# Vision transformer block on one core: a new order of the output and down matmuls, and upper parts moved to ScalarE

## The diff under test

The output steps behind the last scores are put in another order: the transposes of pair 6 come first, the steps of tiles 0 and 1 are taken ahead of those of tiles 2 and 3, and the transposes of the new tiles 0 and 1 stand between the steps of tile 4. The down matmuls go through the blocks `f` on the outside and the tiles inside, chunk by chunk, and the last two blocks of the second chunk tile by tile. The upper parts of the second chunk's hidden numbers are made by ScalarE in place of VectorE. VectorE's lower part of tile 2 is placed ahead of the normalisation of tile 4. The amount of matmuls is unchanged.

```diff
--- before.py
+++ after.py
@@ -62,7 +62,6 @@
 RELUS = 3
 TILE_AFTER = {1: 2, 2: 3, 4: 4}
 
-DOWNS_AT = [[0, 0, 0, 0, 2, 2, 2, 2], [2, 2, 2, 2, 2, 2, 2, 2]]
 EPS = 1e-5
 SCALE = float(HEAD_DIM) ** -0.5
 HIDDEN_KEY = -1e5 / SCALE
@@ -369,11 +368,12 @@
             act.activation(hr[n % RELUS][:, 0:t1 - t0], U_BANK[n % 3][:, 0:t1 - t0], ACT.Relu,
                            bias=cols[:, 24 + f:25 + f]).then_inc(relu_done, 1)
 
-        def hidden_hi(act, f):
-
-            t0, t1, _, _ = FFN_CHUNKS[0]
-            act.wait_ge(relu_done, f + 1)
-            act.activation(h_hi[:, f, t0:t1], hr[f % RELUS][:, 0:t1 - t0], ACT.Copy).then_inc(hh_done[0], 1)
+        def hidden_hi(act, c, f):
+
+            t0, t1, _, _ = FFN_CHUNKS[c]
+            n = c * FT + f
+            act.wait_ge(relu_done, n + 1)
+            act.activation(h_hi[:, f, t0:t1], hr[n % RELUS][:, 0:t1 - t0], ACT.Copy).then_inc(hh_done[c], 1)
 
         @block.scalar
         def _(act):
@@ -472,28 +472,23 @@
 
             for i in range(2):
                 transposed_hi(act, NT + i)
+            for c in range(2):
+                for f in range(FT):
+                    relu(act, c, f)
+                    if f >= 1:
+                        hidden_hi(act, c, f - 1)
+                    if c == 0 and f in TILE_AFTER:
+                        transposed_hi(act, NT + TILE_AFTER[f])
+                hidden_hi(act, c, FT - 1)
+
+
+        def hidden_lo(dve):
+
+            t0, t1, _, _ = FFN_CHUNKS[1]
             for f in range(FT):
-                relu(act, 0, f)
-                if f >= 1:
-                    hidden_hi(act, f - 1)
-                if f in TILE_AFTER:
-                    transposed_hi(act, NT + TILE_AFTER[f])
-            hidden_hi(act, FT - 1)
-            for f in range(FT):
-                relu(act, 1, f)
-
-
-        def hidden(dve):
-
-            t0, t1, _, _ = FFN_CHUNKS[1]
-            for f in range(FT + 1):
-                if f < FT:
-                    dve.wait_ge(relu_done, FT + f + 1)
-                    dve.tensor_copy(h_hi[:, f, t0:t1], hr[(FT + f) % RELUS][:, 0:t1 - t0]).then_inc(hh_done[1], 1)
-                if f >= 1:
-                    dve.wait_ge(hh_done[1], f)
-                    dve.tensor_tensor(h_lo[:, f - 1, t0:t1], hr[(FT + f - 1) % RELUS][:, 0:t1 - t0],
-                                      h_hi[:, f - 1, t0:t1].bitcast(F32), ALU.subtract).then_inc(ff_ready[1], 1)
+                dve.wait_ge(hh_done[1], f + 1)
+                dve.tensor_tensor(h_lo[:, f, t0:t1], hr[(FT + f) % RELUS][:, 0:t1 - t0], h_hi[:, f, t0:t1].bitcast(F32),
+                                  ALU.subtract).then_inc(ff_ready[1], 1)
 
         @block.vector
         def _(dve):
@@ -694,10 +689,11 @@
             together(variance1(3), normalise1(2))
             together(residual(4))
             together(variance1(4), normalise1(3))
+            transposed_lo(NT + 2)
             together(normalise1(4))
-            for i in range(2, NT):
-                transposed_lo(NT + i)
-            hidden(dve)
+            transposed_lo(NT + 3)
+            transposed_lo(NT + 4)
+            hidden_lo(dve)
             for i, (t, n) in enumerate(TILES):
                 dve.wait_ge(f2_done, i + 1)
                 dve.wait_ge(hb1_ready, i + 1)
@@ -898,19 +894,20 @@
                 if j >= 1:
                     attend(j - 1)
             scores(PAIRS - 1)
-            finish(output(0, range(0, PAIRS - 2)))
             probs_transposed(PAIRS - 2)
-            finish(output(1, range(0, PAIRS - 2)))
+            finish(output(0, range(0, 5)))
             attend(PAIRS - 2)
-            finish(output(2, range(0, PAIRS - 2)))
+            finish(output(0, range(5, 6)))
+            finish(output(1, range(0, 6)))
             probs_transposed(PAIRS - 1)
-            for i in range(2):
-                finish(output(i, range(PAIRS - 2, PAIRS - 1)))
+            finish(output(2, range(0, 3)))
             attend(PAIRS - 1)
-            finish(output(2, range(PAIRS - 2, PAIRS - 1)))
-            finish(output(3, range(0, PAIRS - 2)))
-            for i in range(3):
-                finish(output(i, range(PAIRS - 1, PAIRS)))
+            finish(output(0, range(6, 7)))
+            finish(output(1, range(6, 7)))
+            finish(output(2, range(3, 6)))
+            finish(output(0, range(7, 8)))
+            finish(output(1, range(7, 8)))
+            finish(output(2, range(6, 8)))
 
             def up(c, f):
 
@@ -926,37 +923,45 @@
                               start=(m == 0), stop=(m == len(terms) - 1))
                 last.then_inc(f1_done, 1)
 
-            def down(i):
-
-                t, n = TILES[i]
-                chunk = 0 if i < FFN_CHUNKS[0][3] else 1
-                if i < 3:
-                    pe.wait_ge(h_ready, NT + 3 + i)
-                for f in range(FT):
-                    pe.wait_ge(ff_ready[chunk], f + 1)
+            def downs(c):
+
+                order = [(f, i) for f in range(FT) for i in (0, 1)] if c == 0 else [
+                    (f, i) for f in range(FT - 2) for i in (2, 3, 4)] + [(f, i) for i in (2, 3, 4) for f in (FT - 2, FT - 1)]
+                for f, i in order:
+                    t, n = TILES[i]
+                    if f == 0 and i < 3:
+                        pe.wait_ge(h_ready, NT + 3 + i)
+                    pe.wait_ge(ff_ready[c], f + 1)
                     for m, a in enumerate((h_hi, h_lo)):
                         last = mm(D_BANK[i][0:n, 0:DIM], a[:, f, t:t + n], w2q[:, f * DIM:(f + 1) * DIM],
                                   start=(f == 0 and m == 0), stop=(f == FT - 1 and m == 1))
-                        if f == FT - 1 and m == 1:
-                            last.then_inc(f2_done, 1)
-                        yield
-
-            finish(output(3, range(PAIRS - 2, PAIRS)))
-            finish(output(4, range(0, 2)))
+                    if f == FT - 1:
+                        last.then_inc(f2_done, 1)
+                    yield
+
+            finish(output(3, range(0, PAIRS)))
             transposes(NT)
-            finish(output(4, range(2, 4)))
+            finish(output(4, range(0, 3)))
             transposes(NT + 1)
-            finish(output(4, range(4, PAIRS)))
+            finish(output(4, range(3, PAIRS)))
             pe.wait_ge(wff_ready, 2)
-            downs = (p for i in range(NT) for p in down(i))
-            for c in range(2):
-                for f in range(FT):
-                    up(c, f)
-                    if c == 0 and f in TILE_AFTER:
-                        transposes(NT + TILE_AFTER[f])
-                    for _ in range(DOWNS_AT[c][f]):
-                        next(downs, None)
-            finish(downs)
+            first, later = downs(0), downs(1)
+            for f in range(FT):
+                up(0, f)
+                if f in TILE_AFTER:
+                    transposes(NT + TILE_AFTER[f])
+                if f >= 4:
+                    next(first)
+                    next(first)
+            for f in range(FT):
+                if f < 4:
+                    next(first)
+                    next(first)
+                up(1, f)
+                if f >= 3:
+                    for _ in range(3):
+                        next(later)
+            finish(later)
 
 
 def kernel(**inputs):
```

## The program it belongs to

```python
h = _L0_tok_ref(x, W, b, cls_token, pos_embed)            # [16, 37, 256]
h = h + attn(_layernorm(h), W_Q, W_K, W_V, W_O, ...)      # out = einsum('idh,bqih->bqd', W_O, z) + b_O
h = h + ffn(_layernorm(h), W1, b1, W2, b2)

def ffn(x, W1, b1, W2, b2):
    Wq1, Wq2 = _quantize(W1), _quantize(W2)               # entries -1, 0, 1
    h = relu(einsum('bsd,fd->bsf', x, Wq1) + b1)          # 1024 hidden
    return einsum('bsf,df->bsd', h, Wq2) + b2
```

## Where the time went without the edit

| | |
|---|---|
| median of 3 runs | 134.34 us (133.97 to 134.93) |
| the profiled execution's own time | 134.94 us |
| its span in the trace | 133.2 us |
| mean granted TensorE clock | 0.987 |
| TensorE (PE) busy | 117.0 us, 88% |
| VectorE (DVE) busy | 85.5 us, 64% |
| GpSimd (POOL) busy | 64.3 us, 48% |
| ScalarE (ACT) busy | 61.6 us, 46% |

### One profiled run, no edit

How to read it: one execution, slowest core, us unless ns; L and a number is a source line. 1 busy time by engine, 2 the same in 40 slices (tenths; PEclk the granted TensorE clock), 3 DMA queues, 4 the chain that set the end, 5 groups by cost and what they waited for, 6 DMA issues and landing times.

```text
span 133.2 us, 4183 instructions
## 1 busy us (share of the span) xinstructions
PE 117.0 (88%) x1726; PEld 107.3 (81%) x1726; DVE 85.5 (64%) x213; ACT 61.6 (46%) x130; POOL 64.3 (48%) x91
## 2 busy tenths in 40 slices
PE   0599699999799887999999999979997984999992
PEld 0599577878777876999999999979996864999791
DVE  0368887960599397787776878743129987059931
ACT  3564724579332515374666646242220284662400
POOL 6000032798005835799999996324003175498000
PEclk9999999999999999999999999999999998699999
DMA  4899999733534443000000000000000000000032
GB/s 146 292 358 389 424 443 418 298 90 84 107 95 103 90 95 94 7 2 5 5 5 0 5 5 0 5 5 2 0 5 0 0 5 0 0 0 0 0 108 79
DMA packets 3982, 12.55 MB, mean 94 GB/s; under 512 B 915, under 2 KB 1581, under 8 KB 3452
## 3 DMA queue, kind: packets, MB, share of 16 engines
q1 hardware_dynamic: 3964, 12.29, 27.7%
HBM read 9.25 MB, written 0.61 MB: 74 GB/s over the span
## 4 chain that ended last, share of the span: by engine, by line
PE 56%; DVE 16%; DMA 8%; SPq 8%; ACT 6%; issue 3%; POOL 1%; DVEq 0%
PE bank L803 14%; PE bank L745 7%; PE bank L882 7%; PE bank L861 6%; DMA wv_sb<-in_wv 6%; SPq L261 5%; PE bank L938 5%; PE bank L845 4%; PE bank L831 4%; DVE h_lo L495 3%; PE bank L720 3%; ACT below L400 3%; PE bank L925 3%; DVE h_hi L492 2%; DMA Vc<-Vt 2%
## 5 line engine op out<-in xcount | busy, mean ns | idle before, releaser
L288 POOL TENSOR_TENSOR rs<-ve,power 128x1 f32<-128x1 f32 (+1 forms) x10 | 6.3, 632 | 33.3 <-DVE ve L533 33.3
L803 PE MATMUL bank<-xn_hi,wqk_hi 128*128 128x296 f32 x64 | 20.4, 319 | 0.7 <-ACT qk L423 0.7
L803 PE MATMUL bank<-xn_lo,wqk_hi 128*128 128x296 f32 x64 | 19.1, 299 | 0.0
L803 PE MATMUL bank<-xn_hi,wqk_lo 128*128 128x296 f32 x64 | 19.1, 298 | 0.0
L321 POOL TENSOR_TENSOR SM<-SM,top 128x296 f32<-128x296 f32 x16 | 11.6, 745 | 15.2 <-DVE top L637 14.7
L803 PEld LDWEIGHTS bank<-xn_hi,wqk_hi 128*128 128x128 f32 x64 | 12.0, 188 | 1.4 <-ACT qk L423 0.9
L326 POOL TENSOR_TENSOR probs<-probs,rinv 128x296 f32<-128x296 f32 x16 | 10.8, 691 | 4.9 <-DVE rinv L648 4.9
L720 PE MATMUL bank<-xw_hi 128*128 128x256 f32 (+1 forms) x30 | 7.5, 347 | 6.2 <-ACT xw_hi L388 4.9
L745 PE MATMUL bank<-wv_split,xn_hi 128*128 128x512 f32 (+1 forms) x40 | 12.9, 404 | 0.0
L423 ACT ACTIVATE qk<-bank,cols 128x296 f32<-128x296 f32 x16 | 8.0, 511 | 10.1 <-PE bank L803 10.1
L882 PE MATMUL bank<-wo_hi,z_hi 128*128 128x256 f32 (+1 forms) x40 | 11.9, 298 | 0.7 <-DVE z_lo L652 0.7
(11 more groups left out here) (88 smaller groups left out, 333.7 us busy)
## 6 DMA issues: line engine op xcount, KB each, us to landing
xw_sb<-in_xw SPq DMA_DIRECT2D x6, 424.0 KB, 6.3
w_sb<-in_w SPq DMA_DIRECT2D x2, 1024.0 KB, 12.2
Vc<-Vt SPq DMA_DIRECT2D x13, 128.0 KB
wqk_sb<-in_wqk SPq DMA_DIRECT2D x1, 1536.0 KB, 16.2
wv_sb<-in_wv SPq DMA_DIRECT2D x2, 512.0 KB, 8.8
wo_sb<-in_wo SPq DMA_DIRECT2D x1, 1024.0 KB, 18.0
wqk_sb<-in_wqk SPq DMA_DIRECT2D x1, 512.0 KB, 9.3
out<-late SPq DMA_DIRECT2D x4, 128.0 KB, 2.5
```

The costliest lines, as they stand in the source:

```text
L803: last = mm(J_BANK[half][:, 0:HALF], a[:, w], b[:, k, tok], start=(m == 0), stop=(m == len(terms) - 1))
```

## Expected

From the output projection on, TensorE and VectorE were taken to hand the limit back and forth. Gains of 3.4 + 0.9 + 0.8 = 5.1 us, less 0.4, gave about 4.7 us, so 129.7 us (127.8 to 131.9).

## On the chip

Faster: a run takes 3.7% less time than it did.

The changed kernel takes 129.75 us (median of four runs, 128.73 to 131.61) against 134.44 us for the kernel before in the same comparison. The ratio is 0.9625, 95% interval 0.9545 to 0.9706, so the kernel is faster, by 4.7 us between the two medians. The profiled execution took 130.19 us, its span is 128.4 us and its mean granted clock 1.0. The time ahead of the last scores, which the change does not touch, differs from trace to trace: in the eight traces of this study they begin between 83.08 and 85.45 us, here at 84.67 us and in the kernel before at 83.93 us, 0.74 us earlier.

A forecast was written before the change was run, and what follows sets the result against it.

The forecast's parts named there:

- Tile 0's sum closes earlier: Output projection: 21 steps instead of 28 before tile 0's sum closes, 0.7 us idle filled; its addition about 3.4 us earlier.
- The first up matmul: Start of the feed-forward part: about 2 us earlier, recovering the 0.99 us wait before the first transpose and small gaps.
- Tile 4's transposes: Feed-forward part: these transposes at 108.4 us (107.9 to 109) instead of 111.83, 2.8 to 3.9 us earlier.
- VectorE's contention with GpSimd's differences: Ahead of tile 4's transposes: a 1.38 us VectorE operation on one column beside GpSimd's differences; said to remain.
- The clock: Feed-forward part after the idle stretch: granted clock 0.50 costs about 1.7 us; half counted as recovered, 0.8 us.
- The waiting for VectorE: Feed-forward part: about 0.9 us of waiting for VectorE goes, as ScalarE now casts (relu and cast about 1.0 us).
- The costs: 0.4 us subtracted from the gain for new gaps and for three stores closer together.
- The strongest way to end slower: Idle before tile 4's transposes remains, clock stays 1.2 GHz through most of feed-forward: 6 us cost, 135.8 us; slower 0.03.

## Looking back

### Why the prediction was right

**The main cause.** The new order of the output matmuls made the kernel faster. With nothing but that order changed, the time behind the last scores fell by 4.77 us, where the whole change gives 5.54 us (49.27 to 43.73). It acts in three places: 2.20 us by the first up matmul, 1.25 us more by tile 4's transposes, and 1.27 us through TensorE's clock. The rest of the 5.54 us comes from the feed-forward part: 0.42 us from the place of one VectorE operation and 0.77 us from the casts moved to ScalarE together with the new order of the downs, less 0.42 us as the end becomes longer.

**Tile 0's sum closes earlier.** The prediction counted 28 steps of three matmuls ahead of it before and 21 now, and an idle of 0.7 us gone, 3.4 us together. Measured from the last scores, tile 0's addition moved from 16.01 to 12.83 us, 3.18 us earlier. Only 0.5 of the 0.7 us of idle went. The first line is the kernel before, the second the changed one, where TensorE waits for the probabilities of pair 6 instead:

```profile
87.48 0.35 PE L882 MATMUL bank<-wo_hi,z_hi 128*128 128x256 f32 x1 [0.72 <-DVE z_lo L652]
...
88.44 1.14 PE L857 MATMUL bank<-PT,Vc 37*64 37x37 f32 x64 [0.23 <-ACT PT L435]
```

VectorE's normalisation now runs under output matmuls that have to be run anyway, and TensorE's wait of 0.99 us before the first transposes is gone, although these now stand ahead of all steps of tile 4 and not behind two of them. The first up matmul was forecast 2 us earlier and came 2.20 earlier.

**Tile 4's transposes.** They were forecast at 108.4 us, in 107.9 to 109, and came at 108.70. Measured from the scores they moved by 3.87 us. With the output order alone the stretch from the first up to them fell from 5.91 to 4.66 us; placing tile 2's lower part ahead of tile 4's normalisation gave the remaining 0.42 (4.24), and undoing that alone brought 4.67 back. The prediction named that placement without saying which way it acts; it helps, because these transposes write the bank that the lower part reads.

The prediction also said that VectorE's contention with GpSimd's differences remains. In that it missed: it shrank. In the kernel before, the first of two operations on one column takes 1.38 us, and ends at 110.23 us, where GpSimd's second difference ends (108.80 + 1.43). In the changed kernel the first takes 0.49 us, and the second, of 0.65 us, ends with GpSimd's second difference (108.20 and 108.19 us):

```profile
108.80 1.43 POOL L345 TENSOR_TENSOR h_lo<-late,h_hi 128x256 fp32r<-128x256 f32 x2
108.85 1.38 DVE L543 SCALAR_TENSOR_TENSOR rt<-rs,ve 80x1 f32<-80x1 f32 x1 [0.43 <-POOL rs L288]
...
106.77 1.42 POOL L344 TENSOR_TENSOR h_lo<-late,h_hi 128x256 fp32r<-128x256 f32 x2
107.03 0.49 DVE L538 SCALAR_TENSOR_TENSOR rt<-rs,ve 80x1 f32<-80x1 f32 x1
107.55 0.65 DVE L541 SCALAR_TENSOR_TENSOR rt<-rt,rs 80x1 f32<-80x1 f32 x1
```

From the first of these operations to the end of tile 4's normalisation it is 1.62 us (107.03 to 108.65) in place of 2.50 (108.85 to 111.35). That is 0.88 of the 1.67 us by which the way from the first up matmul to tile 4's transposes became shorter (5.91 to 4.24), and part of why they moved by more than forecast.

**The clock.** This term had the right mechanism and a wrong size. Before, TensorE idled 1.98 us before tile 4's transposes, and then ran at a granted clock of 0.53, close to 1.2 GHz, for 3.6 us. The prediction put the loss at 1.7 us and half of it as recovered. Eighteen useless matmuls in that idle stretch of the old kernel held the clock at 1.0 in all four executions and shortened tile 4 to last down from 18.80 to 17.53 us. The loss was therefore 1.27 us, and all of it came back: the changed kernel has 1.00 in the whole stretch. The matmuls at the low clock start 0.21 us apart in place of 0.12, which adds up to 1.5 us; a later up matmul, held by a relu that waits for VectorE, took 0.25 us of that back (it starts 0.45 us behind the matmul ahead of it with the useless matmuls, 0.20 us without). The forecast gain was 0.8, the measured one 1.27.

The Trainium skill, TensorE: Matmul & The Clock Gate, section What's actually happening, says that "the default state is throttled, and activity releases the throttle". The trace agrees, in that the clock fell to 0.53 behind a stretch with nearly no matmuls, and stayed at 1.00 where useless matmuls filled it.

**The waiting for VectorE.** Forecast at 0.9 us, measured at 0.77: with the clock at 1.0, tile 4 to last down takes 17.53 us with the old feed-forward part and 16.76 with the new one. It comes from moving the second chunk's casts to ScalarE: with them back on VectorE it is 17.51. While GpSimd adds its bias rows, VectorE's cast takes 0.86 us in place of 0.32 and the difference 1.04 in place of 0.49, and two such casts start 1.74 us apart, while TensorE's up and down matmuls of one block take 0.61 and 0.71 us. Without the cast the slowed difference alone keeps up, and ScalarE's relu and cast of one block take 0.92 us, under the 1.32 us that TensorE works for it, as the prediction had it (about 1.0 us against 1.1 to 1.3). With the downs run tile by tile and the casts on ScalarE the stretch takes 16.32 us, so the move brings 1.21 us, of which the order by blocks takes 0.44 back.

The Trainium skill, GPSIMD Engine Reference, section Key points, states that GpSimd shares its SBUF interfaces with VectorE and contends with VectorE instructions that run in a 2-port perf mode or have two SBUF inputs. The difference, with its two SBUF inputs, agrees: 1.04 us beside GpSimd and 0.49 without it. The cast has one input and was slowed too; in which mode it ran no run here shows.

**The costs.** 0.4 us was set aside for new gaps and for stores closer together. From the last down to the end it is 2.94 us where it was 2.57. Tiles 2 to 4 now finish within the last microsecond of the downs, all five stores are issued one behind another from 124.32 to 126.64 us, and the last of them has been issued 1.18 us behind the last down, where that was 0.81. Before the last twelve downs TensorE waits for one block's relu, cast and difference, and the first of the twelve starts 0.40 us behind the matmul ahead of it where 0.12 us is usual. Both come from running the downs by blocks: with the downs tile by tile again and all else as changed, it took 42.87 us from the scores to the end in place of 43.73. That part of the change costs 0.86 us in all, 0.43 behind the last down and 0.44 ahead of it. The 0.4 us set aside covers about half. The 0.44 us ahead of the last down are inside the 0.77 us above, and the prediction had not named the order by blocks as the cause of either.

**The sum.** Forecast: 3.4 (tile 4's transposes) + 0.9 (waiting) + 0.8 (clock) - 0.4 (costs) = 4.7 us, and 129.7 us. Measured from the scores, by stage: 2.20 + 1.67 + 2.04 - 0.37 = 5.54 us, less the 0.74 us by which the last scores began later in this trace. The median came at 129.75 us. So close a hit is partly luck. By stage the gain was 0.84 us larger than the sum: 0.47 at tile 4's transposes, 0.47 by the clock and 0.03 at the end, less 0.13 at the waiting. In the profiled execution the later start took most of that back.

**The strongest way to end slower**, a clock at 1.2 GHz through most of the feed-forward part, did not come about. (The forecast for it, 135.8 us, is 0.1 above its own terms, 129.7 + 6.) Even the old output order with the new feed-forward part, which leaves TensorE idle for 1.54 us before tile 4's transposes, kept 1.00.

### What to carry to other kernels

When two engines hand tiles back and forth, order the work of the busy one so that the first tiles close early and the tiles that nobody waits for yet fill the other engine's latency; no instruction becomes faster, and 2.2 us are gained. Judge each part of a composite change alone: here the downs by blocks cost 0.86 us inside a change that is 4.7 us faster, because the sums of three tiles then close together behind the last block, one wait for the last blocks' operands comes late, and all stores leave at the end. Before an idle stretch of a matmul engine is called harmless, look at the granted clock behind it.

### What the runs showed of the hardware

- A wait of TensorE of 1.98 us, with waits of 0.99 and 0.64 us ahead of it, was followed by 3.6 us at a granted clock of 0.53. With one of 1.54 us at the same place, and 1.00 and 0.63 us ahead of it, the clock stayed at 1.00. In the longer stretch, adding eighteen matmuls with no use made the kernel faster, with a ratio of 0.9894 (0.9796 to 0.9992) and 1.27 us less in the stretch behind them.
- A VectorE operation on one column of 80 partitions took 1.38 us beside GpSimd's difference, where the same line took 0.21 us as a median. It started 0.05 us behind the first of two GpSimd differences that ran back to back, and ended when the second ended (110.23 us both). In the changed kernel, where GpSimd's first difference had started 0.26 us ahead of it, it took 0.49 us, and the operation behind it 0.65 us, to the end of the second difference.
- The program ends 2.9 us behind the last matmul when the five stores of the output are issued within 2.3 us (2.94, 2.92, 2.84 and 2.87 us in four kernels), and 2.5 us behind it when they are spread over 4.8 us (2.57, 2.52, 2.51 and 2.51 us).
